# Refined attention: score entries opened by key blocks instead of by whole tiles

## The edit

An S entry of a tile opens when the value blocks that lie under its own columns in the arena have been made, instead of when all value blocks of that tile have. For the second half of the rows, where the transposed heads of the older tile also lie, it opens when the older tile's projection is made. The semaphore that counts made values counts blocks instead of tiles, and its waits are rewritten to that.

```diff
-    def open_entries(k):
-
-        if entry and entry == entry0[k + 1] and entry < J and len(steps) < entry_step[-1] + 5:
-            return entry
-        return entry0[min(k + 2, NT)] if k < 1 or len(steps) > o_at[k - 1] else entry0[k + 1]
+    def blocks_to(k):
+        return sum(i + 1 for i in TILES[:k])
+
+    def freed_by(j):
+
+        K, f, at, w, pair = entries[j]
+        lo, hi = base[K] + at, base[K] + at + w
+        return max([jb for jb in range(TILES[K - 2] + 1) if base[K - 2] + jb * P < hi and base[K - 2] + (jb + 1) * P > lo], default=-1)
+
+    def may_add(k):
+
+        if entry == J or entries[entry][0] > k + 1:
+            return False
+        K, f = entries[entry][0:2]
+        if entry and entry == entry0[K] and len(steps) < entry_step[-1] + 5:
+            return False
+        if K < 2:
+            return True
+        if f:
+            return len(steps) > y_at[K - 2]
+        return len(steps) > max([step for step, kk, jb in value_blocks if kk == K - 2 and jb <= freed_by(entry)], default=-1)
 
     for k in range(NT):
         for n in of_tile[k]:
             while entry <= needs[n]:
-                if entry < open_entries(k - 1 if entries[entry][0] == k else k):
+                if may_add(k):
                     add_entry()
                 else:
                     steps.append(None)
             steps.append(("H", n))
             unit_step.append(len(steps) - 1)
-            if entry < open_entries(k):
+            if may_add(k):
                 add_entry()
...
-                if j == entry0[k] and k >= 2:
-                    sp.wait_ge(pv_made, k - 1)
+                if k >= 2 and (j == entry0[k] or freed_by(j) > freed_by(j - 1)):
+                    sp.wait_ge(pv_made, blocks_to(k - 2) + freed_by(j) + 1)
...
-                if jb == blocks - 1:
-                    last.then_inc(pv_made, 1)
+                last.then_inc(pv_made, 1)
...
             def heads_out(k):
-                act.wait_ge(pv_made, k + 1)
+                act.wait_ge(pv_made, blocks_to(k + 1))
...
             def heads_out(k):
-                dve.wait_ge(pv_made, k + 1)
+                dve.wait_ge(pv_made, blocks_to(k + 1))
```

## The computation

```python
def _forward(x, w_qkv, w_o, log_p, log_a, w1, b1, w2, b2):
    ...
    q = _apply_rope(q, cos, sin)
    k = _apply_rope(k, cos, sin)
    scores = jnp.einsum('bhid,bhjd->bhij', q, k) * scale
    ...
    kerple = -p * jnp.log1p(a * dist[None])
    attn_t = jnp.transpose(scores, (0, 2, 3, 1))
    kerple_t = jnp.broadcast_to(jnp.transpose(kerple, (1, 2, 0))[None], attn_t.shape)
    combined = jnp.concatenate([attn_t, kerple_t], axis=-1)
    hdn = jax.nn.gelu(jnp.dot(combined, w1) + b1, approximate=False)
    refined = jnp.dot(hdn, w2) + b2
    refined = jnp.transpose(refined, (0, 3, 1, 2))
    scores = scores + kerple[None] + refined
    scores = jnp.where(causal[None, None], scores, -jnp.inf)
    weights = jax.nn.softmax(scores, axis=-1)
    out = jnp.einsum('bhij,bhjd->bhid', weights, v)
    ...
```

## Where the time went without the edit

| | us |
|---|---|
| median of three runs (2750.26 to 2762.27) | 2750.27 |
| profiled execution, its own time | 2754.36 |
| its span in the trace | 2752.5 |
| PE busy (matmuls) | 2348.9 (85%) |
| DVE busy | 1745.6 (63%) |
| ACT busy | 1292.1 (47%) |
| POOL busy | 548.5 (20%) |
| hidden matmuls (L1472), idle of PE just before them | 113.8, of it 72.4 for the DMA arena<-xT |

### Profiler output for the unedited kernel

The page is one execution under the profiler, slowest core; times in us unless marked ns, Lnnn a source line. Parts: engine busy times, 40 slices in busy tenths (PEclk is TensorE's granted clock), DMA queues, the critical chain, the costliest instruction groups (busy, mean ns, idle before and its releaser), DMA issues. The chain is left out here.

```text
span 2752.5 us, 33889 instructions
## 1 busy us (share of the span) xinstructions
PE 2348.9 (85%) x11509; PEld 1125.3 (41%) x11509; DVE 1745.6 (63%) x3310; ACT 1292.1 (47%) x2028; POOL 548.5 (20%) x727
## 2 busy tenths in 40 slices
PE   5999989999779478988888798878989787896998
PEld 3433344333357233444443435424344443435433
DVE  5677766777632557756647364557847566484798
ACT  3654546554333235654725446426746547164221
POOL 0000000000042433322314032423413223141000
PEclk9999999999879689999999899989989999998999
DMA  3000000000261223212131120232112120211443
GB/s 98 18 1 1 1 0 0 1 0 1 54 194 52 63 88 85 70 31 66 36 86 44 38 82 1 72 96 66 51 50 69 52 75 17 75 44 60 91 97 77
DMA packets 134955, 144.79 MB, mean 53 GB/s; under 512 B 28624, under 2 KB 106096, under 8 KB 132336
## 3 DMA queue, kind: packets, MB, share of 16 engines
q1 hardware_dynamic: 132752, 138.59, 18.5%
q0 software_dynamic: 2048, 4.20, 0.5%
HBM read 50.85 MB, written 20.59 MB: 26 GB/s over the span
## 5 line engine op out<-in xcount | busy, mean ns | idle before, releaser
L1541 ACT ACTIVATE work<-work 128x1024 f32<-128x1024 f32 (+24 forms) x304 | 281.2, 932 | 507.6 <-DVE work L1626 506.5
L1626 DVE TENSOR_TENSOR work<-ps,hid_tab 128x512 f32<-128x512 f32 (+30 forms) x768 | 352.7, 510 | 204.4 <-PE ps L1472 202.1
L1586 POOL TENSOR_TENSOR arena<-arena,score_tab 128x512 f32<-128x512 f32 (+27 forms) x384 | 361.5, 943 | 585.0 <-PE ps L1472 585.0
L1472 PE MATMUL ps<-arena,kron 64*128 64x512 f32 (+24 forms) x1216 | 321.3, 609 | 113.8 <-DMA arena<-xT 72.4
L569 ACT ACTIVATE ca_p<-ca_s,exp_shift 128x1024 f32<-128x1024 f32 x256 | 271.5, 1111 | 251.3 <-PE ca_s L512 251.3
L1482 PE MATMUL ps<-work,kron 128*64 128x512 f32 (+24 forms) x1216 | 304.2, 578 | 42.6 <-DVE mx L1636 32.6
L1458 PE MATMUL ps<-kT,qs 128*128 128x512 f32 (+7 forms) x768 | 300.8, 519 | 8.7 <-DVE stage L1606 4.7
L581 DVE TENSOR_TENSOR ca_acc<-ca_acc,ca_p 128x1024 f32<-128x1024 f32 x192 | 233.2, 1214 | 72.2 <-ACT ca_p L569 65.3
L512 PE MATMUL ca_s<-qT,kT 64*128 64x512 f32 x1024 | 259.3, 626 | 3.6 <-PEq L66 3.6
L523 PE MATMUL ca_o<-ca_p,V 128*64 128x512 f32 x1024 | 247.5, 605 | 0.0
L1497 PE MATMUL ps<-ident,arena 128*128 128x128 f32 x1152 | 205.0, 304 | 35.4 <-ACT arena L1553 21.5
(11 more groups left out here) (257 smaller groups left out, 2998.7 us busy)
## 6 DMA issues: line engine op xcount, KB each, us to landing
arena<-stage SPq DMA_DIRECT2D x80, 256.0 KB, 3.4
arena<-xT SPq DMA_DIRECT2D x80, 256.0 KB, 3.5
wb<-expert_weights SPq DMA_DIRECT2D x32, 512.0 KB, 6.4
queries<-arena SPq DMA_DIRECT2D x16, 512.0 KB, 3.5
stage<-queries SPq DMA_DIRECT2D x14, 512.0 KB, 4.2
arena<-stage SPq DMA_DIRECT2D x16, 224.0 KB, 3.1
arena<-xT SPq DMA_DIRECT2D x16, 224.0 KB, 3.2
second_weights<-second SPq DMA_DIRECT2D x1, 3472.0 KB, 15.3
```

The costliest lines, as they stand in the source:

```text
L1472: last = nc.tensor.matmul(hp(m, a)[:, 0:groups * w].rearrange("p (g w) -> p g w", g=groups), kron1[half, :], F(n)[half, :, :], start=True, ...
L1541: nc.scalar.activation(h2, h2, ACT.Gelu).then_inc(gelu_made, 1)
L1586: last = nc.gpsimd.tensor_tensor(f, f, score_tab[:, start:start + w], op=ALU.add)
L1626: last = nc.vector.tensor_tensor(hs(n)[:, a * BANK + i * w:a * BANK + i * w + w], hp(m, a)[:, i * w:i * w + w], hid_tab[:, start:start + w ...
```

## A guess before measuring

The prediction took the chain of score matmul, VectorE scaling, DMA and hidden matmul to set the end. Gains of 2.3 and 2 us made 4.3 a batch, 8.6 for two, 7 counted: 2743 us, range 2735 to 2752.

## Measured

The kernel needs nearly the same time, 0.33% less.

The changed kernel takes 2744.64 us (median of 14 runs, 2740.01 to 2749.62) against 2753.62 us for the kernel before (14 runs, 2748.48 to 2762.27): a ratio of 0.9967 with a 95% interval of [0.9956, 0.9978], that is 9 us less, between 6 and 12.

What follows compares the result with a forecast made beforehand.

Steps and rivals of the forecast that it cites:

- The predicted 2743 us, within 0.5% of before: Whole kernel: 2743 us, range 2735 to 2752; chance 0.80 within 0.5%, 0.15 faster, 0.05 slower.
- At the seven-block hand-over the first hidden matmul comes 2.3 us sooner: Seven-block to eight-block tile: the 1.79 us residual gap and 0.53 us of transposes go, about 2.3 of 29.7 us.
- the chain to the first hidden matmul sets the end: At the largest hand-over, score matmul, VectorE scaling, DMA and hidden matmul set the end; the 5.67 us wait stays.
- Pushing a step of transposes behind costs 1.6 us of the sum: Whole kernel: one step of transposes is pushed behind, so 7 us is counted of 8.6 us for two batches.
- At the six-block hand-over 2 us in each batch row: Tile of six blocks: its 1.66 us gap and a 0.41 us transpose pair go, about 2 of 29.3 us.
- At the five-block hand-over nothing: Tile of five blocks: a hidden matmul already fills the step among the value blocks; order shifts, nothing is gained.
- The danger that later value blocks and the projection are delayed by the scores among them: Hand-overs: delays of 1.88 us per entry; four slipped steps per batch give about 2765 us; slower by over 0.5%: 0.05.

## Afterwards

### Why the prediction was right in its total and wrong in its parts

The main cause of the 9 us is one hand-over, the passage of TensorE from the values of the seven-block tile to the scores and hidden matmuls of the eight-block tile, the last and longest. With that tile alone opened by blocks the kernel took 2747.26 us, 8.0 us less than before (between 4.4 and 11.6); with all tiles but that one, 1.7 us less (between 5.0 less and 1.9 more). From the values of the seven-block tile to those of the eight-block tile it takes 157.9 us on average in the four stretches of the changed kernel and of the kernel with only that tile opened, against 161.0 where the last tile opens as before: 3.1 us in each batch row.

Within it there are two causes of about the same size. The first is the rule itself: score entries (a group of score matmuls, its scaling and its copy) stand among the older values, and the first hidden matmul comes sooner. The second is a change of place that the new plan brings along: the transposes of the one-block tile, and with them its values and projection, come later, so that the values and projection slip behind the eighth score entry, whose copy the hidden matmul of 392 columns awaits. Each was tried without the other. All times are in us after the first value matmul of the seven-block tile, means with the range of the batch rows:

| Kernel (batch rows) | first hidden matmul | hidden matmul of 400 columns | next tile's values |
|---|---|---|---|
| last tile by whole tiles: the kernel before, and block rule for all others (4) | 29.7 | 62.0 (61.78 to 62.25) | 161.0 (160.05 to 161.61) |
| last tile by blocks: the changed kernel, and that tile alone (4) | 27.6 | 58.6 (58.50 to 58.75) | 157.9 (157.78 to 158.07) |
| whole tiles, only the work of the one-block tile later: alone, and with that of the two-block tile (4) | 29.1 | 60.1 (59.81 to 60.40) | 158.8 (157.87 to 159.75) |
| last tile by blocks, but that work in its old place (2) | 27.6 | 60.4 (60.32 to 60.56) | 160.4 (160.30 to 160.57) |

At the matmul of 400 columns, the next after that of 392, the change of place alone is worth 1.9 us, the rule alone 1.6, and both together 3.4; these leads are the same at the matmul of 480 columns, some 50 us later. At the next values 2.2, 0.6 and 3.1 us are left, and these last numbers hold other effects as well. Between the matmuls of 480 and 488 columns a batch row takes either 15.8 us, at a granted clock of 0.89 on average, or 14.6 us, at 1.00. In the first and third line of the table half of the batch rows took the longer time, in the second and fourth all. From there to the next values the batch rows differ by up to 1.5 us more (32.0 to 33.4). No run shows whether the change brings any of this about. In whole kernels the change of place alone gave 6.3 us (2.2 to 10.2), the rule alone 3.3 us (between 7.4 less and 0.8 more).

Point by point:

- *The predicted 2743 us, within 0.5% of before.* Measured 2744.64 us, a ratio of 0.9967 [0.9956, 0.9978]. The forecast was 7 us under three runs at 2750.27 us, the measured gain 9 us under fourteen at 2753.62.
- *At the seven-block hand-over the first hidden matmul comes 2.3 us sooner, since the gap for the residual and a pair of transposes move into the wait for the fourth copy* (TensorE waits there for the residual ahead of a transpose). Right: 27.61 and 27.67 us after the first value instead of 29.73 and 29.72, so 2.1 us. The trace shows the gap of 1.79 us unchanged, now inside the copy's flight, and the DMA wait shortened from 5.67 to 3.29 us.
- *This is the gain, since the chain to the first hidden matmul sets the end.* Wrong, and this is the step that failed: the sooner first hidden matmul is about half of the gain there. With the sooner first hidden matmul (27.6 us) and the one-block tile's work in its old place the matmul of 400 columns came 1.6 us sooner, of 3.4 in the changed kernel. The chain has a second wait of the same kind one group of entries later, for which the prediction has no term, and the other 1.9 us were won there.
- *Pushing a step of transposes behind costs 1.6 us of the sum.* Wrong in its sign. With the transposes go the values (1.97 us) and the projection of the one-block tile, and to have these behind the copy's start, not ahead of it, is what pays: the wait ahead of the 392-column matmul fell from 5.16 to 3.28 us, and that matmul came 6.0 and 5.3 us sooner. Up to the matmul of 400 columns, where the projection (3.11 and 3.03 us) now stands, 3.0 and 1.7 us of this were given back.
- *At the six-block hand-over 2 us in each batch row.* Wrong. From first value to first hidden matmul there it is 29.15 us on average in the six stretches with the block rule and 29.18 us in the eight without it and with the two-block tile's work in its old place. The projection already stands at the second score there, so the residual's gap (1.67 us after the change, 1.66 before, in the first batch row) falls ahead of the fourth score and not behind it. Up to the next seven-block values it was even 174.9 us (174.3 to 177.3) against 173.9 us (172.6 to 175.8), ranges that overlap.
- *At the five-block hand-over nothing.* Perhaps too low: from its values to the six-block values 162.8 us (161.9 to 164.0, six stretches) against 163.9 us (162.5 to 164.9, ten stretches), about 1.1 us, within the spread of single stretches.
- *The danger that later value blocks and the projection are delayed by the scores among them.* The delay came: the seven-block tile's projection starts 18.3 instead of 14.2 us after its first value. The stretch still became shorter.

So 4.3 us a batch row were forecast as 2.3 and 2.0, and it became 3.1 at one hand-over, perhaps 1 at another and nothing, or a small loss, at the third. That the total came near the measured one was luck: the terms behind it were others.

The part of the change on the DMA queue, copies starting after the blocks under them, made no measurable difference to the time: with the new plan but the queue waiting for whole tiles the kernel took 2745.11 us, ratio 0.9966. Its first hidden matmul came 1.2 us later than in the changed kernel, and a higher granted clock behind the 392-column matmul (1.00 and 0.76 instead of 0.65 and 0.66 up to the matmul of 400 columns) made that good. Why the clock differs there, and why a batch row takes 15.8 or 14.6 us later on, stays open.

### What to carry to other kernels

In a pipeline of grouped copies, look at what the engine does ahead of the last issue of each group, not only at the wait of the first group: work with slack placed ahead of that issue delays the copy, and placed behind it can run in the copy's flight. Here 4.0 us of values and projection went behind it, the waiting matmul came 3.7 us sooner (0.6 of them won at the first hidden matmul), and 1.9 us were left at the next hidden matmul. When a change of rule shifts a whole plan, list all that shifts with it and test the shift by itself; here it carried about as much as the rule. And follow a gain over several fixed points before counting it: at the first hidden matmul, at the matmul of 400 columns and at the next values the rule alone came to 2.1, 1.6 and 0.6 us.

### What the runs showed of the hardware

A wait cut in two by a short burst was followed by the same slow clock as one in one piece. Windows of the kernel before and of the changed one, from the fourth score to past the first hidden matmuls (us, busy and count of PE, PEld, DVE, ACT, POOL, then granted clock, DMA share, GB/s):

```profile
1557.70:1565.80 8.10, 6.31 (x20) 2.71 (x19) 3.13 (x5) 1.01 (x5) 0.00 (x0) 1.00 0.47 129
1565.80:1571.40 5.60, 0.02 (x1) 0.00 (x0) 1.12 (x1) 1.68 (x3) 0.00 (x0) 0.94 0.73 187
1571.40:1577.00 5.60, 5.50 (x11) 2.27 (x12) 1.29 (x2) 1.39 (x3) 1.27 (x1) 0.50 0.00 0
```

```profile
1558.70:1561.90 3.20, 0.01 (x1) 0.00 (x0) 0.00 (x0) 1.60 (x3) 0.00 (x0) 0.69 0.60 164
1561.90:1567.00 5.10, 5.00 (x10) 2.18 (x11) 1.29 (x2) 1.39 (x3) 1.27 (x1) 0.53 0.00 0
```

After the 5.67 us wait the granted clock is 0.50 of full speed, that is the lower level (1.2 GHz), and after the gap of 1.79 us, a pair of transposes and 3.29 us of wait it is 0.53: the same level, with the first hidden matmuls at 2.08 us for four in both kernels, against 1.13 us for four later. The Trainium skill, "TensorE: Matmul & The Clock Gate", section "HAM oscillation — how this bites in real kernels", describes a kernel in which the DMA wait between bursts of matmuls puts the array back to its slow clock each time; these two rows agree with it. Not every wait in this case was followed by a slow clock: with the new plan and the queue waiting for whole tiles, the 392-column matmul of the first batch row ended a wait of 3.25 us, and from it to the matmul of 400 columns the granted clock was 1.00, the upper level (2.4 GHz), while behind the 3.28 us wait of the changed kernel it was 0.65 on average, between the two levels.
